# One-hot comparisons of VectorE with their column numbers in PSUM

## The diff under test

In `one_hots` and `block_rows` the column numbers become an argument. They are copied once into a PSUM bank for each stage, and the comparisons of layer 0 (from its 14th pass), of layer 1's first loop and of layer 2 read them there. From the 14th pass on, `place` of layer 0 writes and reads its table `tpos` in PSUM as well. The node numbers stay in SBUF, and so do the one-hots that are written.

```diff
--- before.py
+++ after.py
@@ -202,6 +202,10 @@
         PS = [ctx.enter_context(nc.psum_tensor(f"PS{k}", [P, 512], F32)) for k in range(8)]
 
 
+        counts0, counts2 = PS[7][:, 0:P], PS[4][:, 0:P]
+        tpos_late = PS[6][:, 0:R * BLOCKS].rearrange("p (t h) -> p t h", h=BLOCKS)
+
+
         pay_flat = pay[:, :, :].rearrange("p n a -> p (n a)")
 
         def seg_ps(h, q):
@@ -1369,9 +1373,9 @@
             norm_ready()
 
 
-            def block_rows(to, at, n):
-
-                v.tensor_tensor(to, iota[:, 0:BLOCKS].unsqueeze(1).to_broadcast([P, n, BLOCKS]),
+            def block_rows(to, at, n, counts=iota):
+
+                v.tensor_tensor(to, counts[:, 0:BLOCKS].unsqueeze(1).to_broadcast([P, n, BLOCKS]),
                                 hiT[:, bass.ds(at, n)].unsqueeze(2).to_broadcast([P, n, BLOCKS]),
                                 ALU.is_equal).then_inc(s_oh8, 1)
 
@@ -1416,12 +1420,12 @@
                 last.then_inc(acc, 1)
                 dve.wait_ge(acc, 2 * i + h + 1)
 
-            def one_hots(h, keys, ready):
-
-                v.tensor_tensor(onehot[:, h * H:h * H + H, :], iota[:, 0:P].unsqueeze(1).to_broadcast([P, H, P]),
+            def one_hots(h, keys, ready, counts=iota):
+
+                v.tensor_tensor(onehot[:, h * H:h * H + H, :], counts[:, 0:P].unsqueeze(1).to_broadcast([P, H, P]),
                                 keys.unsqueeze(2).to_broadcast([P, H, P]), ALU.is_equal).then_inc(ready, 1)
 
-            def place(i):
+            def place(i, tpos=tpos):
 
                 dve.wait_ge(s_ahead, i + 1)
                 step(v.tensor_tensor(tpos, PS[4][:, 0:R * BLOCKS].rearrange("p (t h) -> p t h", h=BLOCKS),
@@ -1431,13 +1435,13 @@
                 v.tensor_reduce(posT[:, bass.ds(R * i, R)], tpos, AX, ALU.add).then_inc(s_placed, 1)
                 dve.wait_ge(s_placed, i + 1)
 
-            def sum0(i):
-                block_rows(ohp, R * i, R)
+            def sum0(i, counts=iota, tpos=tpos):
+                block_rows(ohp, R * i, R, counts)
                 for (_, h), before in halves(i):
-                    one_hots(h, dst_rel[:, bass.ds(R * i + h * H, H)], s_oh0)
+                    one_hots(h, dst_rel[:, bass.ds(R * i + h * H, H)], s_oh0, counts)
                     if before:
                         sum_blocks(*before, s_seg0, s_acc0, 0)
-                place(i)
+                place(i, tpos)
 
             def sum0_mlp0(i):
 
@@ -1448,7 +1452,9 @@
                 v.tensor_scalar(BT[:, bass.ds(4 * i, 4), :].rearrange("p a f -> p (a f)"), PS[7][:, :], 0.2, None,
                                 ALU.mult).then_inc(s_e0c, 1)
             repeat(dve, GROUPS, sum0_mlp0, done, peel=2)
-            repeat(dve, ITERS, sum0, done, begin=GROUPS)
+            dve.wait_ge(s_e0c, GROUPS)
+            step(v.tensor_copy(counts0, iota[:, 0:P]))
+            repeat(dve, ITERS, lambda i: sum0(i, counts0, tpos_late), done, begin=GROUPS)
             sum_blocks(ITERS - 1, 1, s_seg0, s_acc0, 0)
 
 
@@ -1539,7 +1545,7 @@
                 for (_, h), before in halves(i):
                     if not first(i):
                         dve.wait_ge(s_turn, 2 * i + h - 1)
-                    one_hots(h, dst_rel[:, bass.ds(R * i + h * H, H)], s_oh1)
+                    one_hots(h, dst_rel[:, bass.ds(R * i + h * H, H)], s_oh1, counts0)
                     if before:
                         messages_of(*before)
 
@@ -1802,7 +1809,7 @@
                     done(v.tensor_tensor(sv[:, part], sv[:, part], (rows, mrow)[u // 2][:, part, D + 1], ALU.add))
                     if before:
                         dve.wait_ge(s_seg2, n - 1)
-                    one_hots(h, src_relS[:, bass.ds(H * n, H)], s_oh2)
+                    one_hots(h, src_relS[:, bass.ds(H * n, H)], s_oh2, counts2)
                     done.wait()
                     step(v.scalar_tensor_tensor(lm[:, h, 0:H], sv[:, part], 0.2, sv[:, part], ALU.mult, ALU.max))
                     step(v.tensor_tensor(lm[:, h, 0:H], lm[:, h, 0:H], maskS[:, bass.ds(H * n, H)], ALU.add))
@@ -1820,6 +1827,7 @@
                         dve.wait_ge(s_acc2, n - 1)
                     dve.wait_ge(s_mxt, n + 1)
                     v.tensor_reduce(m_run[0:1, h:h + 1], PS[6][0:1, 0:P], AX, ALU.max).then_inc(s_mnew, 1)
+            step(v.tensor_copy(counts2, iota[:, 0:P]))
             score = block_scores(0, 0)
             for q in range(H):
                 score(q)
```

## The program it belongs to

```python
# E = 100000, N = 6250, D = 128
# layer 0: mean of the neighbours, then a small MLP and a layer norm
msg_sum = segment_sum(h[src], dst, N); cnt = segment_sum(1, dst, N)
# layer 1: message MLP on (h[src], h[dst], edge_attr), summed by src
messages = softplus(concat(h[src], h[dst], edge_attr) @ W1 + b1) @ W2 + b2
aggregated = segment_sum(messages, src, N)
# layer 2: attention with one global maximum, summed by src
edge_e = exp(leaky(values) - max); h_prime = segment_sum(edge_e * h[dst], src, N) / (rowsum + eps)
# layer 3: attention of four heads, softmax over each destination
alpha = softmax_by(dst, leaky(alpha)); out = segment_sum(h[src] * alpha, dst, N)
```

## Baseline

| what | value |
|---|---|
| time, median of 3 runs | 5440.5 us (5437.33 to 5443.68) |
| the profiled execution, its span | 5434.04 us, 5432.2 us |
| busy: TensorE, VectorE, ScalarE, GpSimd | 2891.4, 3027.6, 1403.6, 3627.3 us |
| layer 0's summing, 300 to 1150 us: GpSimd busy, VectorE busy | 671.05, 471.01 of 850 us |
| layer 1's first loop, 1620 to 2560 us: GpSimd busy, VectorE busy | 749.66, 242.77 of 940 us |
| layer 2's loop, 3620 to 4700 us: GpSimd busy, VectorE busy | 830.71, 656.95 of 1080 us |
| one-hots, L1421 (line 1421) | 500 of 819 ns mean |
| score pick of layer 2, L1790, both wide operands in SBUF | 845 of 347 ns mean |
| gap between two indirect DMAs on GpSimd, most often | 0.30 us |

### Profiler output for the unedited kernel

How to read it: one execution, slowest core, us unless ns; L and a number is a source line. 1 busy time by engine, 2 the same in 40 slices (tenths; PEclk the granted TensorE clock), 3 DMA queues, 4 the chain that set the end, 5 groups by cost and what they waited for, 6 DMA issues and landing times.

```text
span 5432.2 us, 88990 instructions
## 1 busy us (share of the span) xinstructions
PE 2891.4 (53%) x17803; PEld 2418.6 (45%) x17804; DVE 3027.6 (56%) x8944; ACT 1403.6 (26%) x3758; POOL 3627.3 (67%) x4307
## 2 busy tenths in 40 slices
PE   5655455440666666666677776215555555435540
PEld 1444344440366555655577765214444444324440
DVE  6655555558422222222577776626666565549995
ACT  1000000000322222222477774213333333331110
POOL 1677777770077777777788882027777777647763
PEclk7766666665788898898899998555555555558875
DMA  2111111110033333333333330052222222200001
GB/s 61 41 50 50 50 50 50 50 50 12 15 98 94 95 95 95 94 95 95 78 85 85 85 84 18 1 76 51 50 51 51 51 51 51 42 28 4 3 3 36
DMA packets 368364, 301.41 MB, mean 55 GB/s; under 512 B 89221, under 2 KB 326485, under 8 KB 367815
## 3 DMA queue, kind: packets, MB, share of 16 engines
q0 software_dynamic: 92960, 164.77, 11.8%
q1 hardware_dynamic: 271268, 134.99, 10.4%
q10 hardware_dynamic: 4098, 1.25, 0.1%
HBM read 234.29 MB, written 69.71 MB: 56 GB/s over the span
## 4 chain that ended last, share of the span: by engine, by line
PE 28%; POOL 26%; issue 21%; DVE 10%; DMA 9%; ACT 3%; POOLq 1%; DVEq 1%; SPq 1%; ACTq 0%
POOL rows L523 8%; POOL mrow L523 6%; PE PS L712 6%; POOL edge L625 5%; DMA messages<-mrow,pidx 4%; PE PS L858 4%; POOL messages L558 4%; DMA rows<-table,idxs 4%; PE PS L870 3%; PE PS L724 2%; PE PS L845 2%; PE PS L804 2%; PE PS L806 1%; PE PS L773 1%; POOL idxs L499 1%
## 5 line engine op out<-in xcount | busy, mean ns | idle before, releaser
L523 POOL DMA_INDIRECT rows<-table,idxs x1250 | 1233.2, 987 | 435.3 <-issue 283.1
L558 POOL DMA_INDIRECT messages<-mrow,pidx x830 | 864.4, 1041 | 331.7 <-issue 232.1
L712 PE MATMUL PS<-rows,onehot 128*128 128x129 f32 x1660 | 341.9, 377 | 490.9 <-DMA rows<-table,idxs 384.4
L712 PEld LDWEIGHTS PS<-rows,onehot 128*128 128x128 f32 x1660 | 301.9, 276 | 516.8 <-issue 516.1
L523 POOL DMA_INDIRECT mrow<-table,idxs x420 | 436.6, 1040 | 116.1 <-issue 102.4
L1551 DVE TENSOR_SCALAR mrow<-pay 128x10 f32 (+1 forms) x166 | 27.3, 164 | 752.6 <-DMA messages<-mrow,pidx 752.6
L1413 DVE TENSOR_TENSOR ACC<-ACC,PS 128x129 f32 x830 | 240.6, 290 | 359.0 <-PE PS L712 242.4
L791 PE MATMUL PS<-ident,onehot 128*128 128x128 f32 x830 | 224.9, 307 | 383.3 <-DVE onehot L1421 380.7
L1421 DVE TENSOR_TENSOR onehot<-iota,dst_rel 128x640 f32<-128x640 f32 x500 | 409.4, 819 | 15.8 <-PE PS L834 1.5
L625 POOL DMA_INDIRECT edge<-table,idxs x306 | 295.1, 964 | 86.5 <-issue 77.6
L858 PE MATMUL PS<-Hn,turned 128*128 x1680 | 234.6, 287 | 163.6 <-ACT turned L1145 163.6
(11 more groups left out here) (451 smaller groups left out, 8471.3 us busy)
## 6 DMA issues: line engine op xcount, KB each, us to landing
edge<-in_edge_attr_dram SPq DMA_DIRECT2D x830, 64.0 KB
rows<-table,idxs POOLq DMA_INDIRECT x1250, 2.5
rows<-messages SPq DMA_DIRECT2D x280, 66.0 KB
mrow<-messages SPq DMA_DIRECT2D x280, 66.0 KB, 1.9
pay<-messages SPq DMA_DIRECT2D x280, 66.0 KB, 1.9
messages<-mrow,pidx POOLq DMA_INDIRECT x830
mrow<-table,idxs POOLq DMA_INDIRECT x420, 2.5
edge<-table,idxs POOLq DMA_INDIRECT x306, 2.3
```

Source lines behind the costliest of these rows:

```text
L523: nc.gpsimd.indirect_dma_start(rings[h // 2][:, j % R, 0:width], None, table[:, :], bass.IndirectOffsetOnAxis(idxs[:, j:j + 1], 0)).then_i ...
L558: nc.gpsimd.indirect_dma_start(messages[:, :], bass.IndirectOffsetOnAxis(pidx[:, j:j + 1], 0), mrow[:, j, :], None, bounds_check=E - 1, oo ...
L712: last = nc.tensor.matmul(seg_ps(h, q), onehot[:, h * H + q, :], rows[:, h * H + q, 0:129], start=True, stop=True)
```

## Expected

GpSimd's back-to-back indirect DMAs were taken to bound all three loops. Of 135 us lost, about 7 and 15 us stay, copies add under 1 us and 5 us come back: 108 us of gain, 5332 us, between 5302 and 5375.

## On the chip

New time over old: 0.9839, so faster.

The changed kernel takes 5353.28 us, median of four runs (5347.96 to 5357.36), against 5439.13 us (5437.33 to 5443.68) for the kernel before: ratio 0.9839, 95% interval 0.9825 to 0.9853. That is 86 us less. Of the profiled executions the span falls from 5432.2 to 5350.0 us, by 82.2 us.

The account below looks back on a forecast made before the run.

Parts of the forecast that it names:

- That two SBUF inputs hold up an issue and one PSUM input doesn't: VectorE against GpSimd's indirect DMAs: two SBUF operands hold something GpSimd needs; a scatter took 1.39 us instead of 0.98.
- The sum of lost issue time, 135 us: GpSimd's issues beyond plain length: gathers 46 + 38 us, scatters 51 us, together 135 us.
- 7 us and 15 us would stay: Loss the change leaves: about 7 us in 13 of layer 0's 83 passes, 15 us from layer 2's score picks.
- GpSimd bounds the kernel: in all three loops: All three loops: GpSimd sets the pace, so each nanosecond an issue loses or wins goes into the time.
- The gaps of 0.30 us as proof: All three loops: indirect DMAs follow each other with gaps of about 0.30 us, no other engine is busy that long.
- 5 us back: Some issues may now fall on other work of VectorE, which returns 5 us of the gain.
- The comparison keeps its length: VectorE's comparison stays as long with a PSUM input, since a PSUM addition took 0.67 us for 490 columns.
- 108 us of gain: Whole kernel: what is left of the 135 us after the parts that stay, the copies and 5 us back.

## Afterwards

### Why the prediction was right, and where it was not

The main cause of the 86 us: VectorE's wide instructions with two SBUF inputs held up GpSimd's indirect DMAs, and with one input in PSUM they don't. In layer 1's first loop 128 scatters that started inside a comparison took 1.353 us instead of 0.985, and after the change 124 such scatters took 0.981. With the change made in layer 1 alone, the kernel took 5376.67 us against 5430.44, ratio 0.9896. With layer 0's table alone put back into SBUF it lost 11 to 14 us of the gain.

The forecast was 5332 us, between 5302 and 5375, and 5353.28 us was measured. The mechanism was right; of the three loops, one didn't follow.

- **That two SBUF inputs hold up an issue and one PSUM input doesn't:** right. It was read from one scatter and one gather of the trace, and held for the comparisons and for the masking of the table. The Trainium skill states it in "SBUF — State Buffer", section "Who interferes with whom": a VectorE instruction with two SBUF inputs contends with a GpSimd instruction that reads SBUF. The trace agrees for indirect DMAs, which take their indices from SBUF: 1.353 us against 0.985. Which of a comparison's two inputs is moved was tested by one run only, with the node numbers in PSUM, and it hardly tells: its scatters met almost no comparison.
- **The sum of lost issue time, 135 us, of which 7 us and 15 us would stay:** nearly right as busy time. GpSimd's issues fell by 120.8 us, where 113 us had been forecast. The 15 us for the score picks of layer 2, which keep two SBUF inputs, were too much: 166 gathers met one before the change and took 0.952 us, as long as those that met nothing. The picks do hold up a gather, but they last 0.35 us, and a held gather ended 0.83 us behind the pick. As a plain one takes 0.94 us, only a pick with over 0.1 us to go costs anything, and little: 16 of the 840 gathers before lost 1.1 us together, and 17 after the change 2.1 us.
- **"GpSimd bounds the kernel: in all three loops":** this is the step that failed. It holds for layers 0 and 1, where 34.5 and 48.9 us came out of the loops. In layer 2 VectorE's own stream takes as long, and the loop shrank by 2.2 us: a quarter of a pass took 6.58 us before and 6.59 after, from 3700 to 4600 us. With layer 2's column numbers put back into SBUF the kernel took 5344.72 us, ratio 0.9840, as fast as the whole change at 0.9839. With five register loads of VectorE left out in each quarter of layer 2, the ratio became 0.9792, a quarter took 6.41 us, and GpSimd was the limit. With its column numbers back in SBUF that kernel took 5325.22 us instead of 5318.51: there the place counted again, by the little that its 12 held gathers lost.
- **The gaps of 0.30 us as proof:** they were the trap behind that step. Between 3700 and 4600 us GpSimd never waited longer before the change, so it looked like the limit of layer 2. The chain of waits from 3640 to 4600 us said the same:

```profile
by line: issue 36.7%; POOL mrow L523 29.0%; POOL rows L523 25.5%; POOL idxs L499 3.0%; DVEq L1403 0.8%; POOLq L499 0.7%; PE PS L834 0.5%; DVE lnp L1790 0.5%; POOLq L76 0.4%; POOLq L511 0.4%; DVE onehot L1421 0.4%; POOLq L87 0.3%; DVE ACC L1
```

  But the long gathers were themselves the waiting: a GpSimd that is faster than VectorE runs up to it, until its issues meet the comparisons and are stretched to VectorE's pace. That account is argued from the traces. Shown is that the stretching was replaced by waits of about its size. In 3700 to 4600 us of the trace before, GpSimd's waits (us, times, longest), among them:

```profile
POOL rows L523 <- issue: 83.8, 275, 0.3
POOL mrow L523 <- issue: 82.9, 272, 0.3
```

  and in the same stretch after:

```profile
POOL rows L527 <- issue: 103.8, 323, 0.8
POOL mrow L527 <- issue: 93.9, 340, 0.3
POOL rows L527 <- PE PS L838: 19.6, 21, 0.9
```

  Longest waits of 0.8 and 0.9 us are new: GpSimd stands before a buffer that TensorE has yet to read. With 11.2 and 11.1 us that the trace before puts down to the copies of indices, that is 189 us before and 217 us after, for 684 gathers each. The gathers' busy time fell from 684.0 to 651.4 us, and the copies of indices took 5.4 us more, so of the 32.6 us nothing was left.
- **"5 us back" for issues that fall on other work:** nothing of the kind is seen in layers 0 and 1; the plain lengths, 0.942 and 0.984 us, hold throughout. The stretch behind layer 2 grew by 4.8 us in the profiled execution; this wasn't looked into.
- **The comparison keeps its length:** right, 815 ns against 819.

So 108 us of gain were forecast and 86 us measured. Layer 2 alone takes away more than that difference: its gathers lost 39 us, 2.2 us of which reached the loop. What the forecast had set too low elsewhere, the score picks and the issues that would fall on other work, made up for a part. That these errors lay on opposite sides was luck, and it brought the number nearer than the account of layer 2 deserved.

### What to carry to other kernels

Where GpSimd issues indirect DMAs back to back, look for issues longer than the shortest of their kind, and for what VectorE was running when they started; if it is a wide instruction with two SBUF inputs, move one input that doesn't change, or a scratch table, to a free PSUM bank. Before the lost time is counted as gain, loop by loop, add up the other engine's stream as well: an engine without waits needn't be the limit if its own instructions are stretched, as the stretch can be the wait in another form, and the chain of waits doesn't show that either. And count how often the two really meet in the loop as it will run: the same comparisons cost 39 us of issue time in one rhythm and 8 us of loop time in another.

### What the runs showed of the hardware

- An issue is held up only if the comparison is there when it starts. In the kernel before, 136 of 137 gathers of layer 0 and all 105 scatters of layer 1 during which a comparison started kept their plain length, 0.95 and 0.98 us. The one gather that didn't had begun inside another instruction with two SBUF inputs; so had one of layer 2, inside a small addition of 0.15 us with a comparison right behind it, and it took 1.67 us. The timeline of the kernel before has a gather that began 0.02 us ahead of a comparison with two SBUF inputs and kept its plain length:

```profile
810.45 0.94 POOL L523 DMA_INDIRECT rows<-table,idxs  x1 [0.30 <-issue]
810.47 0.84 DVE L1421 TENSOR_TENSOR onehot<-iota,dst_rel 128x640 f32<-128x640 f32 x1
```

  A scatter that began 0.28 us behind a comparison's start took 1.39 us, the next one, which met none, 0.98. In "SBUF — State Buffer", section "Who interferes with whom", the Trainium skill says that `tensor_tensor` was not seen to stall a DMA, since it takes only the read interface, while writing descriptors needs the write interface (inferred there). These comparisons are `tensor_tensor`, and they did hold up indirect DMAs, by 0.37 us on average in layer 1: here the measurement decides. An issue that reads its indices first and then needs no reads would fit both, but no run here separates that from other accounts.
- A held issue ends a nearly fixed time after the instruction that held it, whatever that is: on average 0.83 us for gathers behind comparisons of layer 2, 0.82 us behind the masking of the table (both from the kernel before), and 0.85 us for scatters behind comparisons. The short score picks do it too. In the kernel without the loads of block numbers and with the column numbers in SBUF, one that began 0.12 us ahead of a gather stretched it from 0.95 to 1.05 us:

```profile
4105.45 0.34 DVE L1796 SCALAR_TENSOR_TENSOR lnp<-iota,dst_rel,BT 128x128 f32<-128x128 f32 x1
4105.57 1.05 POOL L527 DMA_INDIRECT rows<-table,idxs  x1 [0.30 <-issue]
```

- Loading five block numbers into VectorE's registers takes about 1.2 us of its stream (L1407, pieces of 1.18 to 1.21 us in the chain). Two such loads a quarter are over a third of VectorE's 6.59 us in layer 2, and the busy time doesn't show them.
- TensorE's granted clock in layer 1's first loop was 0.89 before the change, 0.90 after it, and 0.81 when VectorE copied five node numbers to PSUM before each comparison; the matmuls are the same, and the cause stays open. It costs: between 1500 and 2500 us 4404 matmuls were busy for 699.6 us at 0.81, and 4415 for 633.8 us at 0.89.
